# Turning n by a DMA instead of TensorE, and score dots that read the normalised residual, in a fused pair of graph networks

## The chip, the cores and the metric

The kernel runs on one core of a Trainium2 chip. The metric is the time of one execution on the device in microseconds (us), from the first to the last instruction of the program and what lies around them. The kernel before took 2688.26 us (median of three runs, 2687.3 to 2689.11).

## The reference, cut to what matters

x is [128, 128, 256] (128 graphs of 128 nodes with 256 features), adj is [128, 128, 128]. A graph network of three layers is added to x, then a second, simpler one. What the change touches is the first one:

```python
h = relu(layernorm(x));  mask = (adj + eye) > 0
for l in range(3):
    si = h @ attn_w[l, :256];  sj = h @ attn_w[l, 256:]
    scores = leaky_relu(si[:, :, None] + sj[:, None, :] + attn_b[l], 0.2)
    attn = softmax(where(mask, scores, -inf))
    agg = einsum('bij,bjd->bid', attn, h)
    n = layernorm_without_affine(h + agg)
    y = n * g1[l] + beta1[l]
    ff = gelu(y @ W1[l] + b1[l]) @ W2[l] + b2[l]
    h = layernorm(y + ff) * g2[l] + beta2[l]      # called x' below
x = x + h
# then the second network (L1): its own scores, softmax, aggregate, elu
```

## The kernel before, in words

**Tiling.** Four graphs form a group, so a tensor of nodes is [128 partitions, 4 graphs, 256]. A stage is one group in one layer: 32 groups times 3 layers are 96 stages. The stages go through a software pipeline of windows, one per stage. Twelve windows (four groups, three layers) are the body of a loop; the first and the last two dozen are written out.

**A window k** has eight steps, one for each 128 of the 1024 hidden columns. In step m TensorE (PE) makes the hidden block m of stage k (`ffn1`, L425: six matmuls, the f16 high and low parts of y and W1), ScalarE (ACT) makes two GELUs of it (L560), VectorE (DVE) subtracts them into the low part (`gelu_parts`, L672), and PE multiplies block m-2 with W2 (`ffn2`, L439: twelve matmuls). There are three PSUM banks for hidden blocks, so `ffn1` of block m waits for L672 of block m-3, and `ffn2` of block m for L672 of block m. Blocks 6 and 7 are multiplied in the next window.

**Around these steps**, each engine runs the other work in program order:
- DVE, step 0: the eight score dots of stage k+2 (`score_half`, L656), each a product of 256 columns of x' with a row of attn_w, summed. Step 1: statistics of the aggregate of stage k+1 (L734, L650), then the residual of stage k-1 into `rr` (L682), for which `ffn2` of block 0 waits. Step 2: scores and their maximum (L664), for which ACT's exponentials wait. Step 3: statistics of `rr` (L644), then n of stage k+1 into `yb` (L759).
- PE, step 4: n (`yb`, float32) is turned by eight transposes (L508) into the two banks of psG. Step 5: ACT rounds them to f16 (`hth`, L608) and DVE subtracts to get the low part (`htl`, L801). `ffn1` of the next window reads both.
- ACT: exponentials with their table loads in step 2 (L553), the normalising of `rr` in place in step 4 (L539).
- GpSimd (POOL): small per-row sums, then after n `rb = yb*g1 + beta1 + b2` (L889, L892), then x' = rr*g2 + beta2 (L897, L905 into `xs`, in the last layer L903 into `x1`), then the inverse deviations of a new group and of the second network (L841 to L848). These big operations are [128, 1024] float32, each with two SBUF inputs.
- SyncE (SP): loads and stores. It waits in order, with no other engine behind it.

The dots of stage k+2 in layers 1 and 2 wait (L710) for x' of stage k-2, which POOL finished in the window before.

**Three kinds of windows.** The second network takes a third of its work per window, by the phase (k-10) mod 3. Below a window of phase 0 is called A, of phase 1 B, of phase 2 C; they follow each other as A, B, C. A holds the two parts of its aggregate (L493), B eight more dots on DVE (L656 with `hl`), C a second set of exponentials on ACT (`le`). Each window is timed from the start of its first `ffn1` matmul, called T0.

`aggregate`, `ffn1`, `ffn2` are in the PE block; `norm`, `exps`, `gelu` in ACT's; `dot_scores`, `residual`, `score_half` in DVE's.

Of the kernel before, what the change touches and what calls it, by code (L numbers as in the profile page):

```python
# [22 lines left out]
ALU = mybir.AluOpType  # L23
# [7 lines left out]
P = 128  # L31
# [8 lines left out]
GB = 4  # L40
# [5 lines left out]
def graph_networks_kernel(nc, x, adj, attn_w, attn_b, W1, b1, W2, b2, g1, beta1, g2, beta2,  # L46
# [61 lines left out]
    with ExitStack() as ctx:  # L108
# [32 lines left out]
        abk = sb("abk", [L, 1])  # L141
        big_eye = sb("big_eye", [P], BF16)
# [9 lines left out]
        junk = sb("junk", [2 * GB, D], BF16)  # L152
# [70 lines left out]
        scaled = sem("scaled")  # L223
        w_hi = sem("w_hi")
# [19 lines left out]
        nt_ps = sem("nt_ps")  # L244
        h_hi = sem("h_hi")
        h_lo = sem("h_lo")
# [45 lines left out]
        def _(sp):  # L292
# [19 lines left out]

            load_nodes(0, 0)
# [20 lines left out]
            def window(it, k):  # L334
# [19 lines left out]
                if phase == 2 and has_group(it, q - 1):  # L354
                    sp.wait_ge(l_out, group(it, q - 1, 2, 2))
                    apart(sp)
                    sp.dma_start(grp(out_dram, it, q - 1), ob[(q - 1) % 2][:]).then_inc(out_st[(q - 1) % 2], 16)
                for l in prepared(it, k):
                    if l + 1 < L:
                        piece(2 * l + 2)  # L360
                        piece(2 * l + 3)
# [7 lines left out]
        def _(pe):  # L369
# [44 lines left out]
            def ffn1(it, k, m):  # L414
                l, h = layer(k), k % 2
                if m == 0:
                    pe.wait_ge(h_lo, stage(it, k, 2, 2))
                    if isinstance(it, int) and it == 0 and k % SLOTS == 0:
                        pe.wait_ge(w_ok, 2 * l + 2)
                if m >= HB or has(it, k - 1):  # L420
                    pe.wait_ge(g_ok, stage(it, k, MF, m + 1 - HB))
                n = 0
                for c in range(KD):
                    for w, t in ((w1h, hth), (w1h, htl), (w1l, hth)):
                        last = pe.matmul(psH[hid(k, m)][:], w[:, l, c, m * P:(m + 1) * P], t[h][:, c, :],  # L425
                                         start=(n == 0), stop=(n == 3 * KD - 1))
                        n += 1
                last.then_inc(ffn1_ps, 1)
# [20 lines left out]
            def window(it, k):  # L449
# [5 lines left out]
                for step in range(MF):  # L455
# [13 lines left out]
                    if step == 0 and has(it, k + 1):  # L469
                        pe.wait_ge(pt_ok, stage(it, k + 1, 1, 1))  # L470
                        aggregate(pts, xs[(k + 1) % SLOTS], agg_ps)
# [48 lines left out]
        def _(act):  # L520
# [43 lines left out]
            def window(it, k):  # L564
# [4 lines left out]
                for step in range(MF):  # L569
# [57 lines left out]
        def _(dve):  # L627
# [46 lines left out]
            def residual(it, k):  # L674

                dve.wait_ge(rb_ok, stage(it, k, 2, 2))
                if has(it, k - 1):
                    dve.wait_ge(x_ok, stage(it, k - 1, 2, 2))
# [24 lines left out]

            def score_half(it, n, h, q):
# [10 lines left out]
                dot_scores(xs[n % SLOTS], (rows[:, layer(n), 5, :], rows[:, layer(n), 4, :]), h,  # L715
                           scol[n % SLOTS]).then_inc(score_cols, 1)

            def window(it, k):
                q, phase = l1_of(k)
                l1 = has_group(it, q)  # L720
                for step in range(MF):
# [32 lines left out]
                    if step == 3 and has(it, k + 1):  # L754
# [6 lines left out]
                        last.then_inc(n_ok, 1)  # L761
                    if step == 5 and l1 and phase == 0:
# [57 lines left out]
        def _(pool):  # L820
# [28 lines left out]

            def window(it, k):  # L850
                q, phase = l1_of(k)
                l1 = has_group(it, q)
                if has(it, k + 2):
# [40 lines left out]
                if has(it, k - 1):  # L894
                    l, s = layer(k - 1), (k - 1) % SLOTS
                    pool.wait_ge(n2_ok, stage(it, k - 1, 1, 1))
                    pool.tensor_tensor(rr[:], rr[:], rows[:, l, 2:3, :].broadcast_to((P, GB, D)),  # L897
                                       ALU.mult).then_inc(x_ok, 1)
# [5 lines left out]
                    else:  # L904
                        pool.tensor_tensor(xs[s][:], rr[:], rows[:, l, 3:4, :].broadcast_to((P, GB, D)),  # L905
# [39 lines left out]
```

## Time and profile before

| | |
|---|---|
| median of three runs | 2688.26 us |
| the profiled execution | 2688.69 us, its span 2686.9 us |
| granted TensorE clock, mean | 0.972 |
| busy: PE, DVE, ACT, POOL | 2501.1, 2038.7, 2036.4, 1617.0 us |
| DMA | 80.07 MB, 9.4% of 16 engines' span on the kernel's own queue |

The profile is a page of one execution. PE is TensorE's matmuls, PEld its weight loads. "Idle before <-releaser" is how long an engine stood still before an instruction, and whose end let it go on. Matmuls are pipelined: their recorded durations overlap, so the spacing of starts tells what one costs. In timelines each line has the start and the duration in us, the engine, the line of the kernel, and output<-inputs.

### The profile page before, as it was taken

To read this page: it belongs to the slowest core of one execution; us is meant where nothing else is said; L and a number is where in the kernel's file an instruction comes from. 1 tells how busy PE (TensorE), PEld (TensorE's weight loads), DVE (VectorE), ACT (ScalarE), POOL (GpSimd) and SP (SyncE) were. 2 spreads that over 40 slices of the span, in tenths; PEclk is the share of its full clock that TensorE was granted. 3 is DMA by queue.
4 is the path that set the end of the run, shared out by engine and by line. 5 is a ranking of instruction groups with operands and counts; after the bars stand their busy time and mean duration, and the time that the engine had idled before them with its cause. 6 is when DMAs were issued, how large, how long until landed. Compare 5 with 4: busy or idle time off the path is not lost.

```text
span 2686.9 us, 52533 instructions
## 1 busy us (share of the span) xinstructions
PE 2501.1 (93%) x16775; PEld 1785.8 (66%) x16872; DVE 2038.7 (76%) x7280; ACT 2036.4 (76%) x4298; POOL 1617.0 (60%) x1613
## 2 busy tenths in 40 slices
PE   2899999999999999999999999999999999999962
PEld 2677766776667676766667666776766676777641
DVE  3777787778878787778877787877877788877753
ACT  2577778778887887778887888777887878878753
POOL 2355576556765676566665567565765667555662
PEclk8799999999999999999999999999999999999985
DMA  5100010001100020001100011000110001000000
GB/s 170 32 1 1 25 48 5 9 29 52 36 13 9 21 66 24 13 29 32 43 19 9 29 52 38 13 5 25 52 38 13 29 26 47 19 11 28 21 27 33
DMA packets 96571, 80.07 MB, mean 30 GB/s; under 512 B 8208, under 2 KB 94992, under 8 KB 96272
## 3 DMA queue, kind: packets, MB, share of 16 engines
q1 hardware_dynamic: 96272, 76.45, 9.4%
q8 instruction: 143, 2.34, 0.4%
q14 instruction: 156, 1.28, 0.1%
HBM read 59.66 MB, written 16.78 MB: 28 GB/s over the span
## 4 chain that ended last, share of the span: by engine, by line
PE 69%; DVE 13%; ACT 12%; issue 4%; POOL 1%; SPq 1%; DMA 0%; DVEq 0%; another core or an unknown queue 0%; POOLq 0%; ACTq 0%
PE psH L425 27%; PE psY L439 26%; PE psG L409 6%; DVE junk L656 3%; PE psG L508 2%; PE psT L403 2%; ACT psH L560 2%; PE psT L493 2%; DVE glo L672 2%; DVE st L644 2%; PE psT L396 2%; ACT e L553 2%; DVE yb L759 2%; ACT le L553 2%; ACT L560 2%
## 5 line engine op out<-in xcount | busy, mean ns | idle before, releaser
L439 PE MATMUL psY<-w2h,ghi 128*128 128x256 f16 x3072 | 838.3, 273 | 19.9 <-DVE glo L672 12.4
L560 ACT ACTIVATE ghi<-psH,b1col 128x512 f16<-128x512 f32 x768 | 533.1, 694 | 426.2 <-PE psH L425 425.0
L439 PE MATMUL psY<-w2l,ghi 128*128 128x256 f16 x3072 | 837.9, 273 | 0.0
L439 PE MATMUL psY<-w2h,glo 128*128 128x256 f16 x3072 | 837.9, 273 | 0.0
L672 DVE TENSOR_TENSOR glo<-psH,ghi 128x512 f16<-128x512 f32 x768 | 528.2, 688 | 368.5 <-ACT psH L560 368.2
L425 PE MATMUL psH<-hth,w1h 128*128 128x512 f16 x1536 | 582.8, 379 | 9.7 <-DVE glo L672 5.5
L425 PE MATMUL psH<-htl,w1h 128*128 128x512 f16 x1536 | 582.6, 379 | 0.0
L425 PE MATMUL psH<-hth,w1l 128*128 128x512 f16 x1536 | 582.6, 379 | 0.0
L560 ACT ACTIVATE psH<-psH,b1col 128x512 f32<-128x512 f32 x768 | 511.6, 666 | 0.0
L439 PEld LDWEIGHTS psY<-w2h,ghi 128*128 128x128 f16 x3072 | 300.7, 98 | 125.0 <-DVE glo L672 26.1
L439 PEld LDWEIGHTS psY<-w2l,ghi 128*128 128x128 f16 x3072 | 300.8, 98 | 102.4
L439 PEld LDWEIGHTS psY<-w2h,glo 128*128 128x128 f16 x3072 | 300.8, 98 | 35.0
L841 POOL TENSOR_SCALAR ln<-mv 128x4 f32<-128x4 f32 x160 | 38.7, 242 | 413.7 <-DVE mv L650 408.9
L656 DVE CUSTOM_DVE_ANT_0 junk<-xs,rows 128x256 bf16<-128x256 f32 x768 | 273.5, 421 | 9.3 <-issue 9.3
L425 PEld LDWEIGHTS psH<-hth,w1l 128*128 128x128 f16 x1536 | 150.4, 98 | 181.6 <-issue 0.8
L889 POOL TENSOR_TENSOR rb<-yb,rows 128x1024 f32<-128x1024 f32 x96 | 226.3, 2357 | 36.7 <-DVE yb L759 36.7
L897 POOL TENSOR_TENSOR rr<-rr,rows 128x1024 f32<-128x1024 f32 x96 | 225.9, 2354 | 25.6 <-ACT rr L539 25.3
L892 POOL TENSOR_TENSOR rb<-rb,rows 128x1024 f32<-128x1024 f32 x96 | 226.0, 2354 | 7.5
L425 PEld LDWEIGHTS psH<-htl,w1h 128*128 128x128 f16 x1536 | 150.4, 98 | 109.6 <-issue 0.3
L425 PEld LDWEIGHTS psH<-hth,w1h 128*128 128x128 f16 x1536 | 150.4, 98 | 106.2 <-DVE glo L672 6.6
L539 ACT ACTIVATE rr<-rr,ln 128x256 f32<-128x256 f32 x384 | 199.5, 609 | 3.5 <-POOL ln L848 3.5
L856 POOL TENSOR_SCALAR kcol<-scol,abk 128x4 f32<-128x4 f32 x96 | 29.3, 305 | 285.3 <-DVE scol L656 285.3
(89 smaller groups left out, 4384.2 us busy)
## 6 DMA issues: line engine op xcount, KB each, us to landing
xin<-in_x_dram SPq DMA_DIRECT2D x32, 512.0 KB, 4.1
x<-in_x_dram SPq DMA_DIRECT2D x32, 512.0 KB, 5.3
out_dram<-ob SPq DMA_DIRECT2D x32, 512.0 KB, 3.2
adjin<-in_adj_dram SPq DMA_DIRECT2D x32, 256.0 KB, 4.3
adj<-in_adj_dram SPq DMA_DIRECT2D x32, 256.0 KB, 2.9
glo<-in_L_gnn_W_dram SPq DMA_DIRECT2D x3, 1024.0 KB, 5.0
ghi<-in_L_gnn_W_dram SPq DMA_DIRECT2D x3, 1024.0 KB, 5.5
rows<-in_L_gnn_g_dram SPq DMA_DIRECT2D x2, 384.0 KB, 5.1
```

What stands on the lines that cost most here:

```text
L396: pe.matmul(psT[:, b * P:(b + 1) * P], cols[:, b:b + 1].broadcast_to((P, P)), ident[:], start=(b == 0), stop=False, is_transpose=True, ski ...
L409: last = pe.matmul(psG[b // 2][:, b % 2 * D:(b % 2 + 1) * D], pt[:, b, :], vals[:, b, :], start=True, stop=True)
L425: last = pe.matmul(psH[hid(k, m)][:], w[:, l, c, m * P:(m + 1) * P], t[h][:, c, :], start=(n == 0), stop=(n == 3 * KD - 1))
L439: last = pe.matmul(psY[b // 2][:, b % 2 * D:(b % 2 + 1) * D], g[:, c, b * P:(b + 1) * P], w[:, l, c, :], start=(c == 0 and n == 0 and b % ...
L539: last = act.activation(dst[:, b, :], src[:, b, :], func, bias=ln[:, 3, b:b + 1], scale=ln[:, 1, b:b + 1])
L553: last = act.activation(e[:, b, :], v[:, b, :], ACT.Exp, bias=neg[:, b:b + 1], scale=-1.0, accum_out=sums[:, b:b + 1])
L560: last = act.activation(dst, psH[hid(k, m)][:], ACT.Gelu, bias=b1col[:, layer(k), m:m + 1], scale=1.0 / WSCALE)
L656: last = dve.tensor_tensor_reduce(junk[:, h * GB + b, :], src[:, b, :], ws[h], KINK if h else 1.0, 0.0, ALU.mult, ALU.add, cols[:, h * GB ...
L672: dve.tensor_tensor(glo[:, m, :], psH[hid(k, m)][:], ghi[:, m, :], ALU.subtract).then_inc(g_ok, 1)
L889: pool.tensor_tensor(rb[h][:], yb[:], rows[:, l, 0:1, :].broadcast_to((P, GB, D)), ALU.mult).then_inc(rb_ok, 1)
L892: pool.tensor_tensor(rb[h][:], rb[h][:], rows[:, l, 1:2, :].broadcast_to((P, GB, D)), ALU.add).then_inc(rb_ok, 1)
L897: pool.tensor_tensor(rr[:], rr[:], rows[:, l, 2:3, :].broadcast_to((P, GB, D)), ALU.mult).then_inc(x_ok, 1)
```

## The change

n goes from `yb` to `hth` and `htl` by another way. ACT casts n to f16 in step 3 (SBUF to SBUF, the first half of a new tile `nhl`), DVE subtracts in step 4 (two SBUF inputs, the second half), and SP issues two transposing DMAs, [128, 1024] f16 each, into `hth` and `htl`. `nhl` shares its memory with `junk`, where the dots write, so DVE waits for both landings at the head of every window, as `ffn1` does. PE's eight transposes, ACT's L608 and DVE's L801 go. POOL's L889 waits for the low part instead of n.

The dots of layers 1 and 2 read `rr` (the normalised residual) in place of x'. The rows of attn_w are multiplied by g2 of the layer before, and beta2's share is added to the bias, once, ahead of window 0. They wait for ACT's normalising of `rr` instead of for x'. x' is made in `xs` without overwriting `rr`, and the residual of the next stage waits only for its first operation.

```diff
+            def turn_n(it, k):
+                for i, (dst, ready, landed) in enumerate(((hth, n_hi, hth_in), (htl, n_lo, htl_in))):
+                    sp.wait_ge(ready, stage(it, k, 1, 1))
+                    apart(sp)
+                    sp.dma_start_transpose(dst[k % 2][:].rearrange("p c (b i) -> p (c b) i", i=P),
+                                           nhl[:, i].rearrange("p c b d -> p (c b d)")).then_inc(landed, 16)
...
+                if has(it, k + 1):
+                    turn_n(it, k + 1)
...
-                    pe.wait_ge(h_lo, stage(it, k, 2, 2))
+                    pe.wait_ge(hth_in, stage(it, k, 16, 16))
+                    pe.wait_ge(htl_in, stage(it, k, 16, 16))
...
-                    if step == 4 and has(it, k + 1):
-                        pe.wait_ge(n_ok, stage(it, k + 1, 1, 1))
-                        for c, ps in enumerate(psG):
-                            for b in range(GB):
-                                last = pe.transpose(ps[:, b * P:(b + 1) * P], yb[:, b, c * P:(c + 1) * P], ident[:])
-                            last.then_inc(nt_ps, 1)
...
+                    if step == 3 and has(it, k + 1):
+                        act.wait_ge(n_ok, stage(it, k + 1, 1, 1))
+                        act.activation(nhl[:, 0].rearrange("p c b d -> p b c d"),
+                                       yb[:].rearrange("p b (c d) -> p b c d", d=P), ACT.Copy).then_inc(n_hi, 1)
...
-                    if step == 5 and has(it, k + 1):
-                        for c, ps in enumerate(psG):
-                            act.wait_ge(nt_ps, stage(it, k + 1, 2, c + 1))
-                            act.activation(hth[(k + 1) % 2][:, c, :], ps[:], ACT.Copy).then_inc(h_hi, 1)
...
-                        dve.wait_ge(x_ok, stage(it, n - 4, 2, 2))
+                        dve.wait_ge(n2_ok, stage(it, n - 4, 1, 1))
...
-                dot_scores(xs[n % SLOTS], (rows[:, layer(n), 5, :], rows[:, layer(n), 4, :]), h,
+                dot_scores(rr if layer(n) else xs[n % SLOTS], (rows[:, layer(n), 5, :], rows[:, layer(n), 4, :]), h,
...
+                if has(it, k):
+                    dve.wait_ge(hth_in, stage(it, k, 16, 16))
+                    dve.wait_ge(htl_in, stage(it, k, 16, 16))
...
+                    if step == 4 and has(it, k + 1):
+                        dve.wait_ge(n_hi, stage(it, k + 1, 1, 1))
+                        dve.tensor_tensor(nhl[:, 1].rearrange("p c b d -> p b c d"),
+                                          yb[:].rearrange("p b (c d) -> p b c d", d=P),
+                                          nhl[:, 0].rearrange("p c b d -> p b c d"), ALU.subtract).then_inc(n_lo, 1)
...
-                    if step == 5 and has(it, k + 1):
-                        for c, ps in enumerate(psG):
-                            dve.wait_ge(h_hi, stage(it, k + 1, 2, c + 1))
-                            dve.tensor_tensor(htl[(k + 1) % 2][:, c, :], ps[:], hth[(k + 1) % 2][:, c, :],
-                                              ALU.subtract).then_inc(h_lo, 1)
...
-                    pool.wait_ge(n_ok, stage(it, k + 1, 1, 1))
+                    pool.wait_ge(n_lo, stage(it, k + 1, 1, 1))
```

## Rows read from the trace of the kernel before

**Rows 1.** The page: the span, and busy time of each engine.

```profile
span 2686.9 us, 52533 instructions
...
PE 2501.1 (93%) x16775; PEld 1785.8 (66%) x16872; DVE 2038.7 (76%) x7280; ACT 2036.4 (76%) x4298; POOL 1617.0 (60%) x1613
```

**Rows 2.** Timeline of PE, windows A, B and C: starts and waits.

```profile
1047.02 0.38 PE L425 MATMUL psH<-hth,w1h 128*128 128x512 f16 x1
...
1056.35 0.27 PE L439 MATMUL psY<-w2h,ghi 128*128 128x256 f16 x1
...
1073.72 0.38 PE L425 MATMUL psH<-hth,w1h 128*128 128x512 f16 x1
...
1090.18 1.09 PE L508 MATMUL psG<-ident,yb 128*128 128x128 f32 x8 [0.90 <-DVE yb L759]
...
1099.36 0.38 PE L425 MATMUL psH<-hth,w1h 128*128 128x512 f16 x1
...
1118.16 0.28 PE L439 MATMUL psY<-w2h,ghi 128*128 128x256 f16 x1 [0.42 <-DVE glo L672]
...
1125.13 0.38 PE L425 MATMUL psH<-hth,w1h 128*128 128x512 f16 x1
```

**Rows 3.** Groups by line and form: busy us, mean ns; idle before.

```profile
L508 PE MATMUL psG<-ident,yb 128*128 128x128 f32 x768 | 102.0, 276 | 28.2 <-DVE yb L759 28.2
L608 ACT ACTIVATE hth<-psG 128x512 f16<-128x512 f32 x192 | 105.7, 619 | 1.5 <-PE psG L508 1.5
L801 DVE TENSOR_TENSOR htl<-psG,hth 128x512 f16<-128x512 f32 x192 | 122.9, 681 | 0.2 <-ACT hth L608 0.2
L601 ACT ACTIVATE ea<-ea 128x1024 f32<-128x1024 f32 x32 | 33.3, 1042 | 0.0
L636 DVE TENSOR_TENSOR w2l<-ghi,w2h 128x2048 f16<-128x2048 f32 x3 | 6.9, 2292 | 0.1
```

**Rows 4.** Timeline of ACT and DVE: last GELU of step 3, dots, residual.

```profile
1062.64 0.65 ACT L560 ACTIVATE psH<-psH,b1col 128x512 f32<-128x512 f32 x1
...
1089.85 0.65 ACT L560 ACTIVATE psH<-psH,b1col 128x512 f32<-128x512 f32 x1
...
1116.73 0.65 ACT L560 ACTIVATE psH<-psH,b1col 128x512 f32<-128x512 f32 x1
...
1054.05 1.29 DVE L682 SCALAR_TENSOR_TENSOR rr<-psY,rb 128x512 f32<-128x512 f32 x2 [0.20 <-PE psY L439]
...
1074.32 0.42 DVE L656 CUSTOM_DVE_ANT_0 junk<-xs,rows 128x256 bf16<-128x256 f32 x1
```

**Rows 5.** Timeline of POOL: rb of A, last operation of x' in A, B, C.

```profile
1062.58 2.36 POOL L889 TENSOR_TENSOR rb<-yb,rows 128x1024 f32<-128x1024 f32 x1
...
1069.88 2.35 POOL L905 TENSOR_TENSOR xs<-rr,rows 128x1024 f32<-128x1024 f32 x1
...
1097.38 2.35 POOL L905 TENSOR_TENSOR xs<-rr,rows 128x1024 f32<-128x1024 f32 x1
...
1123.03 2.36 POOL L905 TENSOR_TENSOR xs<-rr,rows 128x1024 f32<-128x1024 f32 x1
```

**Rows 6.** Timelines of POOL, DVE and PE near 371 us; PE one round later.

```profile
371.54 2.37 POOL L872 TENSOR_TENSOR x<-x,rows 128x1024 f32<-128x1024 f32 x1
...
371.62 2.56 DVE L656 CUSTOM_DVE_ANT_0 junk<-hl,uu 128x256 bf16<-128x256 f32 x1
...
375.45 0.39 PE L439 MATMUL psY<-w2h,ghi 128*128 128x256 f16 x1 [3.00 <-DVE rr L682]
...
1317.74 0.28 PE L439 MATMUL psY<-w2h,ghi 128*128 128x256 f16 x1 [0.53 <-DVE rr L682]
```

**Rows 7.** DMA issues: output<-input, KB each, us to landing.

```profile
adj<-in_adj_dram SPq DMA_DIRECT2D x32, 256.0 KB, 2.9
b1raw<-in_L_gnn_b_dram SPq DMA_DIRECT2D x3, 4.0 KB, 6.7
```

**Rows 8.** Busy time in one stretch: PE, PEld, DVE, ACT, POOL, PE clock, DMA share, GB/s.

```profile
375.00:378.00 3.00, 2.55 (x13) 1.76 (x14) 3.00 (x13) 1.75 (x3) 0.00 (x0) 0.50 1.06 337
```

More of the change, by code:

```diff
@@ L141, in graph_networks_kernel @@
         abk = sb("abk", [L, 1])
+        shift = sb("shift", [2 * (L - 1)])
         big_eye = sb("big_eye", [P], BF16)
@@ L151, in graph_networks_kernel @@
         scol = [sb(f"scol{i}", [2 * GB]) for i in range(SLOTS)]
-        junk = sb("junk", [2 * GB, D], BF16)
+        nhl = sb("nhl", [2, KD, GB, P], F16)
+        junk = nhl[:].rearrange("p i c b d -> p (i c b d)").bitcast(BF16).rearrange("p (n d) -> p n d", d=D)
         rl = sb("rl", [GB, P])
@@ L223, in graph_networks_kernel @@
         scaled = sem("scaled")
+        shift_ok = sem("shift_ok")
+        fold_ok = sem("fold_ok")
         w_hi = sem("w_hi")
@@ L243, in graph_networks_kernel @@
         n_ok = sem("n_ok")
-        nt_ps = sem("nt_ps")
-        h_hi = sem("h_hi")
-        h_lo = sem("h_lo")
+        n_hi = sem("n_hi")
+        n_lo = sem("n_lo")
+        hth_in = sem("hth_in")
+        htl_in = sem("htl_in")
         rb_ok = sem("rb_ok")
@@ L470, in window @@
                         pe.wait_ge(pt_ok, stage(it, k + 1, 1, 1))
+                        if layer(k + 1) > 0:
+                            pe.wait_ge(x_ok, stage(it, k - 3, 2, 2))
                         aggregate(pts, xs[(k + 1) % SLOTS], agg_ps)
@@ L677, in residual @@
                 if has(it, k - 1):
-                    dve.wait_ge(x_ok, stage(it, k - 1, 2, 2))
+                    dve.wait_ge(x_ok, stage(it, k - 1, 2, 1 if layer(k - 1) < L - 1 else 2))
                 for pr in range(2):
@@ L702, in second_half, with score_shift @@
                 dot_scores(hl, (uu[:, 1, :], uu[:, 0, :]), h, lscol).then_inc(l_cols, 1)
+            def score_shift():
+                for l in range(1, L):
+                    for a in range(2):
+                        i = 2 * (l - 1) + a
+                        last = dve.tensor_tensor_reduce(junk[:, i, :], rows[:, l, 4 + a, :], rows[:, l - 1, 3, :], KINK,
+                                                        0.0, ALU.mult, ALU.add, shift[:, i:i + 1])
+                last.then_inc(shift_ok, 1)
             def score_half(it, n, h, q):
@@ L709, in score_half @@
                     else:
-                        dve.wait_ge(x_ok, stage(it, n - 4, 2, 2))
+                        dve.wait_ge(n2_ok, stage(it, n - 4, 1, 1))
+                        if isinstance(it, int) and it == 0 and n == SLOTS:
+                            dve.wait_ge(fold_ok, 4)
                     if has(it, n - 1):
@@ L797, in window @@
                         gelu_parts(it, k, step)
-                    if step == 5 and has(it, k + 1):
-                        for c, ps in enumerate(psG):
-                            dve.wait_ge(h_hi, stage(it, k + 1, 2, c + 1))
-                            dve.tensor_tensor(htl[(k + 1) % 2][:, c, :], ps[:], hth[(k + 1) % 2][:, c, :],
-                                              ALU.subtract).then_inc(h_lo, 1)
+                if isinstance(it, int) and it == 0 and k == -2:
+                    score_shift()
                 for l in prepared(it, k):
@@ L848, in inverse_std, with fold_scores @@
                 pool.tensor_scalar(ln[:, 3, :], ln[:, 2, :], -1.0, None, ALU.mult).then_inc(s, 1)
+            def fold_scores():
+                pool.wait_ge(shift_ok, 1)
+                for a in range(2):
+                    pool.tensor_tensor(rows[:, 1:L, 4 + a, :], rows[:, 1:L, 4 + a, :], rows[:, 0:L - 1, 2, :],
+                                       ALU.mult).then_inc(fold_ok, 1)
+                by_layer = shift[:].rearrange("p (l a) -> p l a", a=2)
+                for a in range(2):
+                    pool.wait_ge(fold_ok, 2 + a)
+                    pool.tensor_tensor(abk[:, 1:L, :], abk[:, 1:L, :], by_layer[:, :, a:a + 1],
+                                       ALU.add).then_inc(fold_ok, 1)
+                pool.wait_ge(fold_ok, 4)
             def window(it, k):
@@ L852, in window @@
                 l1 = has_group(it, q)
+                if isinstance(it, int) and it == 0 and k == 0:
+                    fold_scores()
                 if has(it, k + 2):
@@ L896, in window @@
                     pool.wait_ge(n2_ok, stage(it, k - 1, 1, 1))
-                    pool.tensor_tensor(rr[:], rr[:], rows[:, l, 2:3, :].broadcast_to((P, GB, D)),
-                                       ALU.mult).then_inc(x_ok, 1)
+                    pool.tensor_tensor(rr[:] if l == L - 1 else xs[s][:], rr[:],
+                                       rows[:, l, 2:3, :].broadcast_to((P, GB, D)), ALU.mult).then_inc(x_ok, 1)
                     pool.wait_ge(x_ok, stage(it, k - 1, 2, 1))
@@ L904, in window @@
                     else:
-                        pool.tensor_tensor(xs[s][:], rr[:], rows[:, l, 3:4, :].broadcast_to((P, GB, D)),
+                        pool.tensor_tensor(xs[s][:], xs[s][:], rows[:, l, 3:4, :].broadcast_to((P, GB, D)),
                                            ALU.add).then_inc(x_ok, 1)
```

## The prediction

> **What bounds the kernel now.** I read the page first: PE is busy for 2501 of 2687 us, and no other engine comes near [rows 1]. So I read PE's own timeline next, window by window, and looked only at the lines that carry a wait. A window A, B and C of one round last 26.70, 25.64 and 25.77 us (1047.02, 1073.72, 1099.36, 1125.13) [rows 2]. A has no wait: PE is full. B waits 0.90 us for n (`yb`) ahead of the transposes. C waits 0.42 us for the low part of block 3, which is late because ACT makes two sets of exponentials. This pattern stands through the whole loop: the waits for n come to 28.2 us [rows 3]. So PE bounds A, and in B and C DVE and ACT are within a microsecond of being the bound. What one part is worth must be asked for each kind of window, not by shares.
>
> **What goes.** The eight transposes of a window record 102.0 / 96 = 1.06 us [rows 3]; the next matmul starts some 0.2 before the tail of the last one ends, so PE gives 0.87 us to them, 0.87 x 96 = 84 us if it bounded everywhere. The wait for n in B goes with them, 0.90 us. ACT's L608, 2 x 0.62, and DVE's L801, 2 x 0.68 [rows 3], lie in the second half of a window, where both engines wait for PE; they are worth nothing by themselves.
>
> **What comes.** ACT's cast of 1024 columns from SBUF: L601 does 1024 in 1.04 us [rows 3]. DVE's subtraction of 1024: L801 gives 0.68 for 512 and L636 2.29 for 2048 [rows 3], so about 1.14. Both stand in a row behind n: the cast cannot begin before ACT's GELU of step 3 is done, at 1063.25, 1090.4 and 1117.3 (start of the last pass plus some 0.6) [rows 4]. The low part is then ready at 1065.4, 1092.6 and 1119.5.
>
> Without anything else, the three windows would change so. **A** is PE-bound and gives the whole 0.87. **B**: PE no longer stands before the transposes, but `ffn2` of block 3 needs L672 of block 3, behind n and the GELU that ends at 1090.4, ready about 1091.1. PE came there at 1090.18 + 1.09 + 1.3 for a hidden block = 1092.6; without the wait and the transposes it would come at 1090.6, so it stands till 1091.2. Of the 1.4 I keep 0.6: the eight dots on `hl` now wait for ACT, whose input comes from POOL later, and a restart costs 0.15. **C**: PE stands at 1118.16 for L672 behind ACT's chain [rows 2]. Earlier arrival only makes that wait longer: 0. Together -1.5 us per three windows.
>
> **What is moved.** POOL's `rb` waits for the low part instead of n. Before, it began at 1062.58 in A [rows 5] and close behind n in B (1090.2) and C (1115.1). So it begins 2.9, 2.4 and 4.4 us later. From there POOL runs four operations of 2.36 us without a pause: x' ends 9.65 us after `rb` began (1062.58 to 1072.23) [rows 5]. Relative to the next T0 it ended at -1.49 (A), +0.37 (B) and +0.27 (C) [rows 2, 5]; in C 0.67 of it was a wait for ACT, which the later start swallows. Adding the delay and what the window got shorter: about +2.3 into B, +3.9 into C, +4.0 into A.
>
> The dots start 0.6 us after T0 (1074.32 against 1073.72) [rows 2, 4] and no longer wait for x'. They now run beside L897 and L905. The trace shows what that means in one place: a dot that met POOL's L872, which also reads two SBUF inputs, took 2.56 us instead of 0.42 and ended with it [rows 6]. In the regular loop no dot met a big POOL operation, as x' always ended before the dots began. So the freed wait comes back as a hold. Two consecutive POOL operations let one dot through between them. Into B the first dot is held to 2.3, and the eight dots end at about 5.1 instead of 3.4: +1.7. Into C: one dot at 1.9, the next at 4.3, all at 6.4: +3.1. Into A, where the dots started 0.9 after T0: +2.8.
>
> This is the rule that speaks against the change. The Trainium skill, "SBUF — State Buffer", section "SBUF: two separate sides", says that GpSimd and a VectorE operation with two SBUF inputs take one shared pair of ports as an exclusive lock for a whole instruction. By that rule each dot would be held to the end of the POOL operation; the trace agrees, with 2.56 us for one dot.
>
> What is queued behind the dots on DVE: L672 of block 0, the statistics, the residual, L664, and with them `ffn2` and the exponentials. In A the residual ends at 1055.25 after a wait of 0.20, and `ffn2` of block 0 starts at 1056.35 [rows 2, 4]: slack 1.3, so +2.8 gives a stall of 1.5. In B the slack is 0.5: 1.2, of which 0.25 is taken up where PE would stand for block 3 anyway. In C the scores are late by 3.1 less waits of about 1.1 and less 0.3 that ACT had over, and ACT's chain ends at `ffn2` of block 3: +1.7. How such a delay passes on can be read near 371 us: 2.14 us of hold, and PE waited 3.00 for the residual, where one round later it waited 0.53 [rows 6].
>
> **The sum.** A: -0.87 + 1.5 = +0.6 (rounded). B: -0.6 + 0.95 = +0.35. C: +1.7. Per three windows +2.65, times 32 = +85. The last window of a round has no slack (the wait of 0.53 [rows 6]) and its ACT waits for POOL's inverse deviations, now later by as much: about 1.5 more per round, 8 rounds, +12. The start of the pipeline has the longer way of n in the open: +3. The fold is four dots and four POOL operations once, hidden by loads or 1 us. Less 4 for the tail, which has no n to turn and whose last windows have no dots. 2688.7 + 96 = 2785. The profiled execution stands 0.4 us over the median, which I neglect.
>
> **The transposing DMAs** are nowhere in this trace. From the low part to the next T0 there are 7.4 us in A, 5.9 in B and 5.6 in C by the times above. SP has its waits of that window behind it by then. Below, a 256 KB load lands 2.9 us after its issue; above, 4 KB in 1024 pieces of 4 bytes took 6.7 [rows 7], and the two are in a row. One alone between 2.9 and 6.7; with the other ahead by 1.15 us, the second lands some 3.3 to 11 us after the low part. I take 5, nearer to the plain load, as the pieces are rows of 256 bytes at least: hidden in all windows. Up to about 7 the landing only replaces part of the hold, since the dots then begin later too: 7 gives +30 us in all.
>
> Two pages bound it otherwise. The Trainium skill, "Advanced Engine Details and Errata", section "X-Bar Transpose (TRN2)", calls these DMAs as fast as regular ones: hidden. "VectorE: DVE Perf Modes" of the Trainium skill, section "The three transpose paths", has 1.31 us for one 128x128 block: eight in a row would be an estimated 10.5 us each, and 21 for both, of which the window hides only a part. No run here shows either yet.
>
> **The rivals.**
> (a) *The hold costs nothing* (faster). Place: the first dots of each window. It decides if POOL and DVE share when both stream, or the cast and subtraction come so much earlier that x' ends by T0, 2.4 us less. Against it the dot of 2.56 us; for it only that it is one form of dot. Then -1.5 x 32 = -48, +12 for the last window, +3 for the start: 2656, up to 2680 with part of a hold.
> (b) *The DMAs are late*. With 10 us from low part to landing, T0 comes 2.6, 4.1 and 4.4 us later; about 5 of these 11 take the place of holds and the lost slack: +6 more per three windows, +190, so 2975. After the gap of 3.00 us PE's granted clock was 0.50, the lower of its two levels (1.2 instead of 2.4 GHz), and thirteen matmuls were 2.55 us busy [rows 8] where twelve take about 1.3: +1.3 for each such gap, 64 of them, 3055. At 7 us it is 2815, at 8 about 2860. It decides above 5.6 us.
> (c) *Nothing measurable*: gain and hold cancel, 2683 to 2694. The hold would have to be half as long as I have it.
>
> **How the numbers follow.** Forecast 0.56 (2725 to 2835, the price of a hold from half the slack to none), (a) 0.17, (b) 0.20, (c) 0.07. A comparison here can tell 0.2%, 5.4 us, from no change. Faster 0.18, same 0.07, slower 0.75. The range takes the forecast, (c), 0.05 of (a) at its upper end and 0.12 of (b), up to some 8.5 us: 2675 to 2900.
>
> **What would show it.** Right: L508 gone; the dots' mean over 0.6 us instead of 0.42, with single dots of 2 us beside L897 and L905; PE's waits for `rr` of 1 us and more in A and B; C's wait for L672 at 2 us. Wrong: PE waiting at its first `ffn1` of a window for a DMA, DVE for `htl_in` (then (b)); dots of 0.42 us throughout (then (a)); POOL's x' ending ahead of T0.

## The result and the profile after

The changed kernel took 2823.28 us (median of four, 2819.66 to 2830.03), the kernel before 2688.48 beside it: ratio 1.0506, interval 1.0493 to 1.0519. It is 134.8 us slower, where 97 were forecast. The profiled execution is the longest of the four, 2830.03 us, and its span is 140.6 us longer than the one before; windows are compared within it.

The page, with the lines that answer to [rows 1], the chain of work that ended last, and two groups (busy us, mean ns, idle before):

```profile
span 2827.5 us, 51493 instructions
...
PE 2480.0 (88%) x16007; PEld 1706.0 (60%) x16104; DVE 2229.2 (79%) x7192; ACT 2029.0 (72%) x4202; POOL 1636.4 (58%) x1617
...
DVE 33%; ACT 33%; PE 17%; issue 10%; POOL 4%; another core or an unknown queue 1%; SPq 1%; DMA 1%; DVEq 0%; ACTq 0%; POOLq 0%
DVE nhl L668 13%; PE psH L441 7%; PE psY L455 6%; DVE glo L684 5%; ACT psH L572 5%; ACT ghi L572 5%; ACT e L565 5%; ACT L572 4%; ACT L565 4%; DVE st L760 3%; ACT rr L551 3%; DVE pts L823 2%; DVE rr L694 2%; DVE vv L676 2%; ACT nhl L616 2%
...
L932 POOL TENSOR_TENSOR rb<-yb,rows 128x1024 f32<-128x1024 f32 x96 | 226.9, 2363 | 368.8 <-DVE nhl L790 368.8
L668 DVE CUSTOM_DVE_ANT_0 nhl<-rr,rows 128x256 bf16<-128x256 f32 x512 | 329.7, 704 | 0.0
```

PE is busy 21 us less, though its transposes were 102.0 [rows 3], and DVE 190 us more. Of the chain PE now holds 17% (69% before), and the largest single line of it is L668, the dots. L668 is busy 329.7 us for 512 instructions, a mean of 0.70 us. By the 0.42 of a lone dot [rows 4] they would take 215. POOL's `rb` waits for the low part, as the change says.

The groups of DVE by form, after (the other dots, and the new subtraction):

```profile
L668 DVE CUSTOM_DVE_ANT_0 nhl<-xs,rows 128x256 bf16<-128x256 f32 x256 | 139.9, 608 | 10.8 <-issue 10.8
...
L790 DVE TENSOR_TENSOR nhl<-yb,nhl 128x1024 f16<-128x1024 f32 x96 | 117.6, 1225 | 27.7 <-ACT nhl L616 27.7
```

What PE waited for, after (us in total, times, longest):

```profile
PE psY L455 <- DVE rr L694: 93.1, 65, 6.4
PE psT L411 <- DVE lnmax L676: 55.7, 28, 2.6
PE psY L455 <- DVE glo L684: 44.9, 51, 1.3
```

The first two lines are new in size: before, they were 7.5 and 3.1 us. The wait for n [rows 3] is gone. Where the time came, by kind of window, against the same windows of before (T0 to T0, 94 windows; `A`, `B`, `C` without the first two and last two windows of a round of twelve, which stand apart):

| windows | number | more than before, us | per window | forecast per window |
|---|---|---|---|---|
| first round | 12 | +7.9 | +0.7 | +1.0 |
| A | 14 | +3.2 | +0.23 | +0.6 |
| B | 21 | +1.9 | +0.09 | +0.35 |
| C | 21 | +74.3 | +3.54 | +1.7 |
| 1st and 2nd of a round | 14 | +13.1 | +0.9 | +1.15 |
| 11th of a round (an A) | 6 | +11.6 | +1.9 | +0.6 |
| 12th of a round (a B) | 6 | +22.9 | +3.8 | +1.85 |

C alone is more than half. (The 95th window, in the tail, is 0.9 us shorter and not in the table.) PE's timeline, an A, a B and a C of the changed kernel (they answer to [rows 2]):

```profile
1179.97 0.38 PE L441 MATMUL psH<-hth,w1h 128*128 128x512 f16 x1
...
1190.28 0.28 PE L455 MATMUL psY<-w2h,ghi 128*128 128x256 f16 x1 [0.82 <-DVE rr L694]
...
1206.90 0.38 PE L441 MATMUL psH<-hth,w1h 128*128 128x512 f16 x1
...
1216.97 0.28 PE L455 MATMUL psY<-w2h,ghi 128*128 128x256 f16 x1 [1.02 <-DVE rr L694]
...
1232.54 0.38 PE L441 MATMUL psH<-hth,w1h 128*128 128x512 f16 x1
...
1242.85 0.75 PE L411 MATMUL psT<-ident,scol 128*128 128x128 f32 x4 [2.55 <-DVE lnmax L676]
...
1243.82 0.63 PE L441 MATMUL psH<-hth,w1h 128*128 128x512 f16 x1
...
1255.69 0.28 PE L455 MATMUL psY<-w2h,ghi 128*128 128x256 f16 x1 [1.19 <-DVE glo L684]
...
1262.66 0.38 PE L441 MATMUL psH<-hth,w1h 128*128 128x512 f16 x1
```

A lasts 26.93, B 25.64, C 30.12 us. In C PE stands 2.55 us ahead of the scores of stage k+2, and the `ffn1` matmuls after it take 0.63 us instead of 0.38. Why it stands is on DVE and POOL of the same window (timelines, DVE first; start, duration):

```profile
1233.42 1.06 DVE L668 CUSTOM_DVE_ANT_0 nhl<-rr,rows 128x256 bf16<-128x256 f32 x1
...
1234.41 2.57 DVE L668 CUSTOM_DVE_ANT_0 nhl<-rr,rows 128x256 bf16<-128x256 f32 x1
...
1236.91 0.41 DVE L668 CUSTOM_DVE_ANT_0 nhl<-rr,rows 128x256 bf16<-128x256 f32 x1
...
1238.99 0.68 DVE L684 TENSOR_TENSOR glo<-psH,ghi 128x512 f16<-128x512 f32 x1
1239.59 1.41 DVE L760 BATCH_NORM_STATS2 st<-psG 128x6 f32<-128x256 f32 x4
...
1242.63 0.08 DVE L676 DVE_READ_ACCUMULATOR2_ANT lnmax<- 128x1 f32 x1
...
1231.85 2.35 POOL L940 TENSOR_TENSOR xs<-rr,rows 128x1024 f32<-128x1024 f32 x1
...
1234.28 2.42 POOL L948 TENSOR_TENSOR xs<-xs,rows 128x1024 f32<-128x1024 f32 x1
```

Two dots run until 0.28 us past the end of a POOL operation: the first with L940, the second, 2.57 us, with L948. The eighth ends 6.45 us after T0, where it ended at 3.4 before. The second network's maxima (L676, `lnmax`, in before L664) come behind the dots and free the PSUM bank `psT` for the scores. They end at T0 + 10.2. Before, they ended at T0 + 6.7 (1106.01) and PE came to the scores at T0 + 7.6 (1106.95), so that the slack was 0.9 us, and 3.4 us of lateness left 2.5 of stall.

The granted clock of PE, busy time of each engine in the stretch behind that wait, and in one of the same place in another C window (PE, PEld, DVE, ACT, POOL, clock, DMA share, GB/s):

```profile
1242.85:1246.38 3.53, 3.53 (x12) 1.55 (x13) 2.60 (x11) 1.14 (x4) 2.71 (x2) 0.56 0.00 0
1660.35:1664.35 4.00, 4.00 (x27) 2.68 (x28) 3.14 (x12) 2.98 (x7) 4.00 (x3) 1.00 0.95 276
```

Both windows have the wait (2.55 and 2.20 us). Behind the first the clock was 0.56, mostly the lower level (1.2 GHz), and 12 matmuls filled 3.5 us; behind the second it stayed at 2.4 GHz and 27 went through in 4. All 21 C windows have the wait, 2.1 to 2.6 us. Five kept the clock and lasted 28.1 to 28.5 us; sixteen show 0.57 to 0.62 and lasted 29.0 to 30.1. The five that kept the clock last 28.22 on the mean: with 25.77 before, the wait is +2.45 in a C window. The clock is +1.1 on the mean of all 21, +1.5 where it falls.

PE's wait for block 3 stands in a C window still, as before the change (0.42 us then): it is 1.29 in the five windows that kept the clock, longer by the 0.87 that the transposes gave back. So ACT's chain is still the one that ends last in C, at T0 + 21.1 to 21.6 where it was 18.8. It is late because the scores, from which it starts, come to PE's turn at T0 + 9.9 to 10.3 instead of 7.6.

The transposing DMAs: issue to landing by the median, and one pair on SP's queue in the C window above:

```profile
hth<-nhl SPq DMA_TRANSPOSE x96, 3.2
htl<-nhl SPq DMA_TRANSPOSE x96, 3.1
```

```profile
1255.98 1.24 SPq L323 DMA_TRANSPOSE hth<-nhl  x1
1257.34 1.27 SPq L323 DMA_TRANSPOSE htl<-nhl  x1
```

The second lands about 1260.4, 2.2 us ahead of the T0 that follows.

### The profile page after: what moved, and what is told of

Same layout as the page of the kernel before. It is cut to its first block, busy times and chain, and to the rows that moved or that the text cites. A ratio compares the mean times of both kernels' runs of the same rounds, so it can differ in the third digit from the quotient of the medians.

```text
span 2827.5 us, 51493 instructions
## 1 busy us (share of the span) xinstructions
PE 2480.0 (88%) x16007; PEld 1706.0 (60%) x16104; DVE 2229.2 (79%) x7192; ACT 2029.0 (72%) x4202; POOL 1636.4 (58%) x1617
## 3 DMA queue, kind: packets, MB, share of 16 engines
q8 instruction: 136, 2.23, 0.3%
## 4 chain that ended last, share of the span: by engine, by line
DVE 33%; ACT 33%; PE 17%; issue 10%; POOL 4%; another core or an unknown queue 1%; SPq 1%; DMA 1%; DVEq 0%; ACTq 0%; POOLq 0%
DVE nhl L668 13%; PE psH L441 7%; PE psY L455 6%; DVE glo L684 5%; ACT psH L572 5%; ACT ghi L572 5%; ACT e L565 5%; ACT L572 4%; ACT L565 4%; DVE st L760 3%; ACT rr L551 3%; DVE pts L823 2%; DVE rr L694 2%; DVE vv L676 2%; ACT nhl L616 2%
## 5 line engine op out<-in xcount | busy, mean ns | idle before, releaser
L684 DVE TENSOR_TENSOR glo<-psH,ghi 128x512 f16<-128x512 f32 x768 | 526.6, 686 | 370.8 <-ACT psH L572 370.7
L441 PE MATMUL psH<-hth,w1h 128*128 128x512 f16 x1536 | 593.1, 386 | 14.9 <-issue 5.1
L441 PE MATMUL psH<-htl,w1h 128*128 128x512 f16 x1536 | 592.9, 386 | 0.0
L441 PE MATMUL psH<-hth,w1l 128*128 128x512 f16 x1536 | 591.8, 385 | 0.0
L668 DVE CUSTOM_DVE_ANT_0 nhl<-rr,rows 128x256 bf16<-128x256 f32 x512 | 329.7, 704 | 0.0
L558 ACT ACTIVATE rl<-psT,kcol 128x128 f32<-128x128 f32 x384 | 109.2, 368 | 108.2 <-PE psT L413 76.9
L871 POOL TENSOR_TENSOR ln<-ln,mhalf 128x4 f32<-128x4 f32 x160 | 179.1, 1119 | 13.3
```

The costliest lines, as they stand in the source:

```text
L558: last = act.activation(r[:, b, :], psT[:, b * P:(b + 1) * P], ACT.Relu, bias=cols[:, b:b + 1], scale=KINK)
L668: last = dve.tensor_tensor_reduce(junk[:, h * GB + b, :], src[:, b, :], ws[h], KINK if h else 1.0, 0.0, ALU.mult, ALU.add, cols[:, h * GB ...
L684: dve.tensor_tensor(glo[:, m, :], psH[hid(k, m)][:], ghi[:, m, :], ALU.subtract).then_inc(g_ok, 1)
L871: pool.tensor_tensor(ln[:, 1, :], ln[:, 0, :], mhalf[:], ALU.pow).then_inc(s, 1)
```

## The experiments

**The second half alone.** The kernel before, with the dots on the normalised residual; n is turned by PE as before.

```diff
-                        dve.wait_ge(x_ok, stage(it, n - 4, 2, 2))
+                        dve.wait_ge(n2_ok, stage(it, n - 4, 1, 1))
...
-                dot_scores(xs[n % SLOTS], (rows[:, layer(n), 5, :], rows[:, layer(n), 4, :]), h,
+                dot_scores(rr if layer(n) else xs[n % SLOTS], (rows[:, layer(n), 5, :], rows[:, layer(n), 4, :]), h,
```

> The kernel before with the second half of the change alone: dots of layers 1 and 2 read rr with folded weights, x' is made out of place; n still goes over TensorE and POOL's rb waits for n. My theory (the cost of the change is x' meeting the dots on the ports that VectorE and GpSimd share): x' still ends before the dots begin, so no dot is held; 2688 to 2692 us, dots 0.42 us in the mean. Rival (the out-of-place x', the fold or reading rr costs by itself): 2720 or more.

Measured: 2685.5 us, ratio 0.9989 (0.9979 to 0.9998); A 26.70, B 25.63, C 25.77. The dots stay at 0.420 us. That is 2.5 us under my range. Reading `rr` costs nothing while x' ends ahead of them; the gain of 0.1% is just clear of noise (the interval ends at 0.9998), and its cause was not looked for.

**The first half alone.** The changed kernel, with the dots on x' again and waiting for it.

```diff
-                        dve.wait_ge(n2_ok, stage(it, n - 4, 1, 1))
+                        dve.wait_ge(x_ok, stage(it, n - 4, 2, 2))
...
-                dot_scores(rr if layer(n) else xs[n % SLOTS], (rows[:, layer(n), 5, :], rows[:, layer(n), 4, :]), h,
+                dot_scores(xs[n % SLOTS], (rows[:, layer(n), 5, :], rows[:, layer(n), 4, :]), h,
```

> The changed kernel with the first half alone: n turned by DMA, but the dots of layers 1 and 2 read x' with the old weights and wait for it. My theory: what was a hold becomes a wait; the dots begin when POOL's x' ends, 2.3 to 4 us after the window's first matmul, so it is as slow as the changed kernel or up to 0.4 us a window slower: 2820 to 2860 us, dots near 0.42 us in layers 1 and 2. Rival (the hold costs more than a wait would): 2760 or less.

Measured: 2880.06 us, ratio 1.0709 (1.0691 to 1.0727), slower than I expected. The dots of the layers are one group here (the first layer's among them), and stand before they start instead of running long:

```profile
L668 DVE CUSTOM_DVE_ANT_0 nhl<-xs,rows 128x256 bf16<-128x256 f32 x768 | 322.7, 484 | 190.6 <-POOL xs L942 119.8 <-issue 70.8
```

The half that turns n is what costs (the runs below part its transfers from what it makes late); the folded dots take 57 us of it back (2880 to 2823). A wait for the whole of x' is dearer here than a hold by it. Under the hold, two of the eight dots are done when x' ends, 0.35 us of DVE each; the rest of the difference was not taken apart.

**x' made small.** The DVE side is unchanged and POOL's operations of x' are cut, the first as shown, the others likewise.

```diff
-                    pool.tensor_tensor(rr[:] if l == L - 1 else xs[s][:], rr[:],
-                                       rows[:, l, 2:3, :].broadcast_to((P, GB, D)), ALU.mult).then_inc(x_ok, 1)
+                    pool.tensor_tensor(rr[:, :, 0:1] if l == L - 1 else xs[s][:, :, 0:1], rr[:, :, 0:1],
+                                       rows[:, l, 2:3, 0:1].broadcast_to((P, GB, 1)), ALU.mult).then_inc(x_ok, 1)
```

> The changed kernel with POOL's two operations for x' cut to one column of each graph; x' is left out, so its output is not the reference's. My theory: with nothing of 2.36 us beside the dots they take 0.42 us, A and B give what the transposes cost, C nothing: 2688 - 48 = 2640 us, at most 2660. Rival (the landing of the transposing DMAs, or the longer way of n through ACT and DVE, is the cost): it stays at 2780 or more.

Measured: 2643.52 us, ratio 0.9832 (0.9812 to 0.9851): 180 us less than the changed kernel. The dots by form:

```profile
L668 DVE CUSTOM_DVE_ANT_0 nhl<-rr,rows 128x256 bf16<-128x256 f32 x512 | 181.8, 420 | 0.0
```

A is 26.02, B 24.53, C 25.77: all that the change was to give is there once x' is out of the way, 0.68 us in A, 1.1 in B, nothing in C. But this run takes away POOL's time as well as its reading, so it doesn't tell a hold from lateness.

**POOL as busy, but not reading.** The operations of x' are replaced by memsets of 2.23 us each, which read no SBUF; the first is shown.

```diff
-                    pool.tensor_tensor(rr[:] if l == L - 1 else xs[s][:], rr[:],
-                                       rows[:, l, 2:3, :].broadcast_to((P, GB, D)), ALU.mult).then_inc(x_ok, 1)
+                    apart(pool)
+                    pool.memset(pad[:, 0], 1.0).then_inc(x_ok, 1)
```

> The changed kernel with each of POOL's two operations for x' replaced by a memset of 2560 columns, about as long but with no SBUF input; x' is left out, so its output is not the reference's. This parts a hold at the ports from POOL merely being late with its small sums. If the ports are it: dots 0.42 us, 2640 to 2690 us. If POOL's lateness is it (kcol, the inverse deviations): dots may be short but the time stays at 2780 or more. If a GpSimd instruction that only writes holds the dots too: dots 0.7 us and 2800 or more.

Measured: 2706.85 us, ratio 1.0067 (1.0047 to 1.0087), 17 us over the 2690 that I expected at most. Groups by form, DVE's dots and one of POOL's memsets, and what PE waited for:

```profile
L669 DVE CUSTOM_DVE_ANT_0 nhl<-rr,rows 128x256 bf16<-128x256 f32 x512 | 181.6, 421 | 0.0
```

```profile
L942 POOL MEMSET pad<- 128x2560 bf16 x96 | 214.4, 2233 | 7.3 <-ACT rr L552 7.3
```

```profile
PE psY L456 <- DVE rr L695: 45.2, 8, 6.3
```

This splits the loss. The dots are back at 0.421 us beside a POOL that is busy as long, and A, B and C are at 26.02, 24.7 and 25.78 (every third C at 26.34), near the kernel without x': in the windows inside a round the loss is the hold, and a hold needs POOL to read. Of the 63 us over the run without x', 51 stand in the last two windows of a round: the 11th costs 28.6 us (26.7 before) and the 12th mostly 33 to 35 (27.9 before). That is POOL's lateness, a second cause. In the 11th no dot is held. In the 12th it works in two steps. ACT normalises `x` there into `hl` for the second network, for which POOL must first finish the inverse deviations behind x'. The dots on `hl` are then so late that they meet two more operations of POOL with two SBUF inputs, which this run leaves as they are: L916, which adds beta2 in the last layer, and L921, which adds to the output. So the 12th window has holds too. DVE, POOL and PE of the run with memsets:

```profile
1319.41 2.60 DVE L669 CUSTOM_DVE_ANT_0 nhl<-hl,uu 128x256 bf16<-128x256 f32 x1
1321.94 2.55 DVE L669 CUSTOM_DVE_ANT_0 nhl<-hl,uu 128x256 bf16<-128x256 f32 x1
```

```profile
1319.39 2.34 POOL L916 TENSOR_TENSOR x<-x,rows 128x1024 f32<-128x1024 f32 x1
1321.69 2.52 POOL L921 TENSOR_TENSOR ob<-ob,x 128x1024 f32<-128x1024 f32 x1
```

```profile
1325.83 0.39 PE L456 MATMUL psY<-w2h,ghi 128*128 128x256 f16 x1 [6.26 <-DVE rr L695]
```

The second of these dots shares no tensor with the operation that holds it (`hl` and `uu` against `ob` and `x`), so a hold doesn't need a common tile. With two dots held PE stands 6.26 us; with one, as in most 12th windows of the changed kernel, 4.09, which is less by one hold; with none, in the run without x', 1.10. In the changed kernel, POOL, ACT, DVE and PE of such a window, one timeline each:

```profile
1372.43 2.36 POOL L946 TENSOR_TENSOR x<-x,rr 128x1024 f32<-128x1024 f32 x1 [0.16 <-POOL rr L940]
...
1379.45 0.24 POOL L876 TENSOR_SCALAR ln<-ln 128x4 f32<-128x4 f32 x1 [0.19 <-POOL ln L873]
...
1382.56 2.60 POOL L915 TENSOR_TENSOR x<-x,rows 128x1024 f32<-128x1024 f32 x1
```

```profile
1379.73 2.07 ACT L551 ACTIVATE hl<-x,ln 128x256 f32<-128x256 f32 x4 [3.35 <-POOL ln L876]
```

```profile
1382.88 2.56 DVE L668 CUSTOM_DVE_ANT_0 nhl<-hl,uu 128x256 bf16<-128x256 f32 x1
```

```profile
1386.78 0.39 PE L455 MATMUL psY<-w2h,ghi 128*128 128x256 f16 x1 [4.09 <-DVE rr L694]
```

**The two kinds of hold apart.** x' is full-sized only where it runs into a C window (`phase == 1`), and in the other kernel only where it runs into an A or B (`phase != 1`).

```diff
+                    w = D if phase == 1 else 1
-                    pool.tensor_tensor(rr[:] if l == L - 1 else xs[s][:], rr[:],
-                                       rows[:, l, 2:3, :].broadcast_to((P, GB, D)), ALU.mult).then_inc(x_ok, 1)
+                    pool.tensor_tensor(rr[:, :, 0:w] if l == L - 1 else xs[s][:, :, 0:w], rr[:, :, 0:w],
+                                       rows[:, l, 2:3, 0:w].broadcast_to((P, GB, w)), ALU.mult).then_inc(x_ok, 1)
```

> Leaves out part of the computation: x' is full-sized only where it runs into a C window; where it runs into an A or a B window its two operations are cut to one column per block, so that the time shows the price of the holds in C alone. My theory (the holds in C by themselves make the scores late, and with the gap the clock falls): C windows stay at 28 to 30 us as in the changed kernel, A and B fall to the 26.0 and 24.5 of the kernel without x'. 24 C windows of about +3.5 us and three of +1.3 in the first round: 2643 + 84 + 4, so 2715 to 2745. Rival (C is long because the delays of A and B are carried into it): C falls to 26 to 27 us, and the kernel to under 2690.

> Leaves out part of the computation: x' is full-sized where it runs into A and B windows, and cut to one column per block where it runs into a C window. My theory: C windows at 25.8, A at 26.9, B at 25.6, the last two windows of a round at about 28.6 and 31. Of the 180 us between the changed kernel and the one without x', the 92 that are not C's: 2720 to 2750. If this and the run with C alone add up to the 180, the holds of the windows are independent of each other; if one was only carried from the other, the two sum to clearly more than 180 (each blocks by itself) or less. Rival (carried over): under 2690 or over 2760.

Measured: with C alone 2725.55 us, ratio 1.0137 (1.012 to 1.0154); with A and B alone 2746.5, ratio 1.0216 (1.0199 to 1.0233). Over the kernel without x' these are 82 and 103 us, together 185 where both at once cost 180: the two are independent, and nothing is carried from A and B into C. PE's waits for `lnmax`, with C alone and then with A and B alone:

```profile
PE psT L411 <- DVE lnmax L676: 58.5, 26, 3.0
```

```profile
PE psT L411 <- DVE lnmax L676: 2.9, 4, 0.9
```

With C alone, C windows last 28.1 to 30.2 us between an A of 26.02 and a B of 24.53; with A and B alone they last 25.78.

**No transposing DMAs** after the first round; the semaphores are raised instead.

```diff
+                    if isinstance(it, int) and it == 0:
                         sp.dma_start_transpose(dst[k % 2][:].rearrange("p c (b i) -> p (c b) i", i=P),
                                                nhl[:, i].rearrange("p c b d -> p (c b d)")).then_inc(landed, 16)
+                    else:
+                        sp.sem_inc(landed, 16)
```

> The changed kernel, but from the second round of twelve windows on the transposing DMAs are left out and their semaphores raised at once, so TensorE reads old data and the output is not the reference's. In the changed kernel's trace they land 3.1 us after issue, some 5 us ahead of need. My theory: they cost nothing, 2815 to 2830 us as the changed kernel. Rival (DMA traffic or the landing costs time): 2790 or less.

Measured: 2826.05 us, ratio 1.0512 (1.0491 to 1.0533), as the changed kernel. The transfers cost nothing that the time shows.

**x' half a window later.** In layers 0 and 1 its addition moves to the next window, behind POOL's small sums, where DVE is past the dots.

```diff
+                if has(it, k - 2) and layer(k - 2) < L - 1:
+                    l, s = layer(k - 2), (k - 2) % SLOTS
+                    pool.wait_ge(x_ok, stage(it, k - 2, 2, 1))
+                    pool.tensor_tensor(xs[s][:], xs[s][:], rows[:, l, 3:4, :].broadcast_to((P, GB, D)),
+                                       ALU.add).then_inc(x_ok, 1)
```

> The changed kernel with the second operation of x' (the add, layers 0 and 1) moved to the next window, behind POOL's small sums for n, where POOL is idle. One operation of 2.36 us less between the low part and the dots: it ends about 0 into B, 1.7 into C and 1.6 into A after the window's first matmul. My theory: dots about 0.5 us, C stands about 1.2 us for them instead of 3.6; in the last four windows of a round (layer 2) nothing changes. 2740 to 2770 us. Rival (the hold is only one dot wherever they meet, so an operation less frees nothing): 2800 or more.

Measured: 2717.14 us, ratio 1.0106 (1.0089 to 1.0123), better than I expected. B falls to 24.55 and C to 26.0 to 26.4; the last two windows of a round stay at 28.6 and 30 to 32.

**`rb` begun at n.** Its first operation waits for n as before the change, only its second for the low part.

```diff
-                    pool.wait_ge(n_lo, stage(it, k + 1, 1, 1))
+                    pool.wait_ge(n_ok, stage(it, k + 1, 1, 1))
...
                     pool.wait_ge(rb_ok, stage(it, k + 1, 2, 1))
+                    pool.wait_ge(n_lo, stage(it, k + 1, 1, 1))
```

> The changed kernel with POOL's first operation of rb waiting for n, the second for the low part. My theory: POOL's chain begins up to 2.4 us earlier and x' ends about 1 into B, 1.6 into C and A after the first matmul; but in A and B the subtraction for the low part now meets rb's first operation and is held up to 1 us, its mean 1.23 us rises to 1.6 to 2. 2720 to 2770 us. Rival (the held subtraction costs as much as the dots gain): 2800 or more.

Measured: 2683.37 us, ratio 0.9983 (0.9973 to 0.9992): one wait moved takes back 140 us. That is 37 us under my range of 2720 to 2770: I had counted the dots of the layers and nothing for the last windows of a round, which give some 30 us of it. They fall to 27.07 and 28.4, as no dot on `hl` meets L915 there any more; C is 26.5 to 27.0. The price is that the subtraction is held now:

```profile
L790 DVE TENSOR_TENSOR nhl<-yb,nhl 128x1024 f16<-128x1024 f32 x96 | 161.2, 1680 | 27.8 <-ACT nhl L616 27.8
```

**Both moves together** (the two diffs above).

> Both moves together (rb's first operation at n, the add of x' in the next window). My theory: outside the last four windows of a round no dot meets a big POOL operation; A 26.0, B 24.6, C 25.8 us as in the run with x' left out, the last windows of a round in between: 2645 to 2680 us, faster than the kernel before. Rival (holds of the subtraction or of the second network's dots, now beside the moved add, take it back): 2690 or more.

Measured: 2666.36 us, ratio 0.9913 (0.9897 to 0.993). This beats both kernels, by 0.9% the one before: 22 us under it and 157 under the change. A is 26.02, B 24.94, C 25.77. The dots' mean is 0.421 us; what is left of PE's waits:

```profile
PE psY L455 <- DVE glo L684: 59.5, 78, 1.3
...
PE psY L455 <- DVE rr L694: 13.8, 8, 3.8
```

**Both, with all of `rb` at n.**

> As the version that beats both kernels, but both operations of rb begin at n instead of the first alone. It computes all. If what counts is only when POOL's chain ends, it is 0 to 5 us faster than that version (2660 to 2667). If the subtraction of the low part is held by rb's second operation as well, its mean goes from 1.69 us to 3 or more, and the low part and its transpose come later: up to 2690. I expect 2660 to 2685, with the mean of the subtraction at 2 to 4 us.

Measured: 2683.87 us, ratio 0.9986 (0.9976 to 0.9995). The dots stay at 0.420, but two of three C windows rise to 26.65, and the subtraction pays a second time:

```profile
L790 DVE TENSOR_TENSOR nhl<-yb,nhl 128x1024 f16<-128x1024 f32 x96 | 196.2, 2044 | 27.7 <-ACT nhl L616 27.7
```

In such a C window it is `rb`'s second operation that holds it, for 2.61 us in all. DVE makes a low part (L684) only behind it, and PE stands for that; DVE, POOL and PE:

```profile
800.28 2.61 DVE L790 TENSOR_TENSOR nhl<-yb,nhl 128x1024 f16<-128x1024 f32 x1 [0.28 <-ACT nhl L616]
```

```profile
799.46 2.35 POOL L940 TENSOR_TENSOR rb<-rb,rows 128x1024 f32<-128x1024 f32 x1
```

```profile
803.55 0.28 PE L455 MATMUL psY<-w2h,ghi 128*128 128x256 f16 x1 [0.71 <-DVE glo L684]
```

So an earlier POOL isn't better in itself; what it reads beside DVE must fall between DVE's operations with two SBUF inputs, and least of all on one with a low part behind it for which PE waits.

## Why the prediction came out as it did

**The hold was forecast rightly.** The later `rb` pushes x' into the next window, where it holds the dots. The dots' mean is 0.70 us (over 0.6 was asked), L508 is gone, and one dot ends with each of the two operations (2.57 us beside L948). The reverse is shown by the runs with x' small and with memsets. Of the signs that were named, two came out short: PE's waits for `rr` are 0.82 in A and 1.02 in B, where 1 and more was asked, and C's wait for L672 (L684 now) is 1.3 at most instead of 2, as PE has already stood for the scores. The Trainium skill, "SBUF — State Buffer", section "SBUF: two separate sides", limits the lock, for a VectorE operation with two SBUF inputs, to a GpSimd operation that reads SBUF; the memset run agrees, 0.421 us beside a busy POOL.

**The step that failed is the size of C**, +1.7 us forecast and +3.54 measured: over 21 windows 39 us, as much as the whole miss of 38. I let the lateness of 3.1 us go into ACT's chain, less 1.1 of waits and less 0.3 that ACT had over. What took up the lateness was smaller and stood elsewhere: the scores wait on PE for their bank, 3.4 us late (a subtraction and the statistics come between), with a slack of only 0.9, and from there ACT's chain passed all of it on: 2.45. That the transposes give C nothing was right, as the 0.87 went into the wait for block 3. The other 1.1 is the clock, which I had priced in a rival (+1.3 for each gap of 3.00 us) and left out of the forecast. Sixteen of 21 gaps of 2.1 to 2.6 us were followed by the lower level, at 1.5 us each.

**Luck.** The eighth dot of a C window ends 6.45 us after T0, and 6.4 was forecast from an x' that ends at 3.9. But the terms given for that (0.37, a delay of 2.4, a window shorter by 0.6) make 3.4. It ended at 4.2, because `rb` of the B window began 3.7 us later than before (T0 + 20.21 against T0 + 16.49), not 2.4. Two errors met.

**The last windows of a round** were mis-sized as well: measured +34.5 in six rounds (the 11th and 12th together), where the forecast makes 14.7 of terms A, B and the 1.5 for the last. I had named ACT's wait for the inverse deviations; in a 12th window it was 3.35. What I left out is that the dots on `hl` then run into L915: a hold of 2.1 us, without which PE's 4.09 would be some 1.9, or 1.4 more than the 0.53 of before and near my 1.5 (an estimate from the waits with two dots held and with one, 6.26 and 4.09). The lower clock is in it too, as in C: the granted clock of the window shown was 0.95, where it had been 1.00.

**A and B** cost less than forecast, +0.23 and +0.09 against +0.6 and +0.35, which over 35 windows takes 11 us off. In the run without x' the gain in B was 1.1 us, not 0.6, and in A 0.68, not 0.87. Of the sizes in these sums, 1.14 us for the subtraction was 1.23, and 1.04 for the cast was 1.06 (L616, 101.3 / 96).

**Rival (a)**, that the hold costs nothing, was given 2656 to 2680; its condition was not met. Without x' the kernel takes 2643.5, near what the terms -48 and +3 make of 2688.7; but A gave less than its term and B more, so the sum is closer than its parts. **Rival (b)**, late transfers, fell: they land 3.2 and 3.1 us after their issue by the median, the later some 3.3 us behind the low part (its subtraction ends at 1257.14 in the C window shown), where I took 5, and leaving them out changes nothing. The Trainium skill, "Advanced Engine Details and Errata", section "X-Bar Transpose (TRN2)", has them as fast as regular DMAs. The trace agrees: a plain load of 256 KB took 3.1 to 3.9 us in this execution. By "VectorE: DVE Perf Modes" of the Trainium skill, section "The three transpose paths", eight blocks in a row would have been an estimated 10.5 us; the eight blocks of one DMA don't follow one another at that price. **Rival (c)** fell with the C windows.

**The tail and the start**: the first T0 comes 2.0 us later (3 forecast). The 94 windows and this make 136.9 of the 140.6 us, and the tail costs the other 3.7, where I had taken off 4.

**Open.** The clock's part isn't tried by an edit; it is read from windows with the same wait and another clock. Why the clock stays up in five of 21 is not settled. Nor is the split of the last windows between lateness, hold and clock tried by an edit of its own.

## What to carry to other kernels

When an operation is freed from waiting for another engine's result, ask what it will now run beside: a freed wait for x' became a hold by x', and the length of the loss was set by when POOL's chain began, so that one semaphore moved (`rb` at n) was worth 140 us. Price a delay at every consumer behind it on the engine, PSUM banks to be freed among them, and take the one with the least slack; the largest one here was a wait for the second network's maxima. Follow the delayed work further, too: late dots met two more operations of POOL, and a run that takes away one hold can still have others in it. Where a trace shows the clock falling behind a gap, put its price on gaps of that size into the forecast, not into a rival.

## What the runs showed of the hardware

- A dot of two SBUF inputs on DVE was held until 0.28 us past the end of a POOL operation with two SBUF inputs (2.57 us instead of 0.41), with a tensor in common or without, while POOL memsets of 2.23 us left it at 0.421. Between two such operations one dot got through. The same holds a plain subtraction of 1024 columns: 1.23 us alone, 1.68 and 2.04 on the mean when `rb` was begun ahead of it.
- Two transposing DMAs of [128, 1024] f16 within SBUF landed 3.2 and 3.1 us after their issue by the median (3.0 to 5.1 in all), each keeping SP's queue for 1.25 us, and disturbed nothing that the time shows.
- After PE had stood for 2.1 to 2.6 us its granted clock was mostly at 1.2 GHz over the next 4 us in sixteen of 21 windows and at 2.4 GHz in five, at the same place of the same code.
